# Turns of outputs, maxima and batch moved behind the first half of a group's maxima, ahead of its scores

## The edit

The steps turn_out, turn_batch, project and turn_max of a group are gathered in a list of their own, and put behind the first half of the group's maxima and ahead of its scores; before, they stood between the value matmuls and the maxima. Their order among themselves, the normalise steps, and the closing list of the last batch stay.

```diff
+        turned = []
         if previous and g == 2:
-            steps.append(("turn_out", 1, 1))
+            turned.append(("turn_out", 1, 1))
         if g == half + 2:
-            steps.append(("turn_out", 0, 0))
+            turned.append(("turn_out", 0, 0))
         if last and g == half + 4:
             steps.append(("normalise", 0))
         if project and g == 4:
             steps.append(("normalise", 1))
         if project and g in (6, 7):
-            steps.append(("turn_batch", g - 6))
+            turned.append(("turn_batch", g - 6))
         if project and g in (8, 9):
-            steps.append(("project", g - 8))
-        steps += [("turn_max", by, h) for h, (by, place) in enumerate(turns) if place == g and by <= ahead]
+            turned.append(("project", g - 8))
+        turned += [("turn_max", by, h) for h, (by, place) in enumerate(turns) if place == g and by <= ahead]
...
-        steps += now[:len(now) // 2]
+        steps += now[:len(now) // 2] + turned
         for x in range(PAIRS):
             steps.append(("scores", g, x))
         steps += now[len(now) // 2:]
```

## The program it belongs to

```python
x = x + attn_a(layernorm(x)); x = x + ffn(layernorm(x))
x = x + attn_b(layernorm(x)); x = x + ffn(layernorm(x))

# attn (a: causal mask, b: none; b has biases)
q, k, v = heads(x @ wq), heads(x @ wk), heads(x @ wv)   # 16 heads of 8
q, k = rope(q), rope(k)
att = softmax(q @ k.T * 8 ** -0.5)                       # 1024 x 1024 per head
y = merge_heads(att @ v) @ w_proj
```

## Baseline

| | before |
|---|---|
| median of 3 runs | 1621.99 us (1621.77 to 1622.64) |
| profiled execution, own time | 1626.04 us |
| its span | 1624.3 us |
| mean granted TensorE clock | 0.956 |
| PE busy | 1519.5 us (94%) |
| DVE busy | 1357.3 us (84%) |
| ACT busy | 1163.1 us (72%) |
| POOL busy | 287.2 us (18%) |

### Profiler output for the unedited kernel

How to read it: one execution, slowest core, us unless ns; L and a number is a source line. 1 busy time by engine, 2 the same in 40 slices (tenths; PEclk the granted TensorE clock), 3 DMA queues, 4 the chain that set the end, 5 groups by cost and what they waited for, 6 DMA issues and landing times. The chain is left out here.

```text
span 1624.3 us, 33833 instructions
## 1 busy us (share of the span) xinstructions
PE 1519.5 (94%) x11680; PEld 664.9 (41%) x11680; DVE 1357.3 (84%) x3342; ACT 1163.1 (72%) x2360; POOL 287.2 (18%) x545
## 2 busy tenths in 40 slices
PE   6689999999999899984999999999999999998998
PEld 3324444444444366752233333333333333334766
DVE  6788888888888268885999999999999999963787
ACT  4517777767767767754288887888788878886776
POOL 5712222222222211134002000000000000001110
PEclk9759999999999999987599999999999999998999
DMA  5431111211111000019441111111111111000000
GB/s 154 131 95 32 38 57 32 61 33 53 40 33 32 2 1 1 0 29 140 76 106 32 32 31 32 32 32 31 31 31 32 31 31 24 11 3 1 14 19 20
DMA packets 102278, 65.60 MB, mean 40 GB/s; under 512 B 63448, under 2 KB 87128, under 8 KB 102128
## 3 DMA queue, kind: packets, MB, share of 16 engines
q1 hardware_dynamic: 102128, 63.67, 17.7%
HBM read 46.06 MB, written 17.56 MB: 39 GB/s over the span
## 5 line engine op out<-in xcount | busy, mean ns | idle before, releaser
L1259 DVE TENSOR_REDUCE ab_maxima<-ab_psA 128x1 f32<-128x512 f32 x1024 | 632.6, 683 | 24.0 <-PE ab_psA L1314 20.5
L1217 ACT ACTIVATE ab_weights<-ab_psB 128x512 f32<-128x512 f32 x1024 | 528.4, 602 | 107.7 <-PE ab_psB L1365 107.5
L1217 ACT ACTIVATE aa_weights<-aa_psB 128x512 f32<-128x512 f32 (+1 forms) x640 | 303.3, 560 | 89.5 <-PE aa_psB L1365 89.1
L1365 PE MATMUL ab_psB<-Q,K 64*128 64x512 bf16 x2048 | 271.7, 377 | 0.1
L1387 PE MATMUL ab_psO<-ab_weights,ab_values 128*9 128x512 f32 x2048 | 267.8, 595 | 0.4 <-ACT ab_weights L1217 0.4
L1259 DVE TENSOR_REDUCE aa_maxima<-aa_psA 128x1 f32<-128x512 f32 (+2 forms) x384 | 226.3, 640 | 48.9 <-PE aa_psA L1314 47.8
L1314 PE MATMUL ab_psA<-K,Q 64*128 64x512 bf16 x1024 | 252.2, 396 | 14.8 <-DVE ab_maxima L1226 12.4
L1314 PEld LDWEIGHTS ab_psA<-K,Q 64*128 64x128 bf16 x1024 | 76.5, 93 | 277.0 <-DVE ab_maxima L1259 235.4
L1314 PE MATMUL aa_psA<-K,Q 64*128 64x512 bf16 (+3 forms) x768 | 181.4, 343 | 8.5 <-DVE aa_maxima L1259 1.3
L1365 PE MATMUL aa_psB<-Q,K 64*128 64x512 bf16 (+3 forms) x1536 | 171.4, 326 | 0.1
L1387 PE MATMUL aa_psO<-aa_weights,aa_values 128*9 128x512 f32 (+3 forms) x1536 | 154.3, 489 | 8.5 <-ACT aa_weights L1217 6.8
(11 more groups left out here) (155 smaller groups left out, 1537.4 us busy)
## 6 DMA issues: line engine op xcount, KB each, us to landing
Q<-q_parts_b SPq DMA_DIRECT2D x288, 32.0 KB
K<-k_parts_b SPq DMA_DIRECT2D x288, 32.0 KB
Q<-q_parts_a SPq DMA_DIRECT2D x64, 96.0 KB
K<-k_parts_a SPq DMA_DIRECT2D x64, 96.0 KB
q_parts_a<-qk_split SPq DMA_DIRECT2D x24, 128.0 KB, 2.4
k_parts_a<-qk_split SPq DMA_DIRECT2D x24, 128.0 KB, 2.4
q_parts_b<-qk_split SPq DMA_DIRECT2D x24, 128.0 KB, 2.8
k_parts_b<-qk_split SPq DMA_DIRECT2D x24, 128.0 KB, 3.3
```

What stands on the lines that cost most here:

```text
L1217: act.activation(weights[:, weight_slot(b, r, unit), 0:n], psB[:, at % SCORE_SLOTS, 0:n], ACT.Exp, scale=SCALE).then_inc(b_read, 1)
L1259: dve.tensor_reduce(maxima[:, s].rearrange("p (j t) h -> p j t h", t=KB)[:, j:j + pairs, qt, half:half + 1], bank[:, 0:pairs * n].rearrang ...
L1365: mm = pe.matmul(psB[:, slot, at:at + CHUNK - n0], span(K[q], n, e, x, P * kb, P), span(Q[q], n, e, x, CHUNK * h + n0, CHUNK - n0), start= ...
```

## Expected

The prediction took TensorE to bound both attention layers; +8 us in the second, +4 us in the first and 2 us given back summed to +10 us, 1632 us, range 1621 to 1642.

## On the chip

New time over old: 1.0044, so close to no change.

The median went from 1621.88 us (1621.45 to 1622.64, 4 runs) to 1631.09 us (1626.03 to 1632.04, 4 runs): ratio 1.0044, 95% interval 1.0028 to 1.0060, that is 4.5 to 9.7 us slower.

A forecast was written before the change was run, and what follows sets the result against it.

The forecast's parts named there:

- +8 us in the second attention: Second attention: nearly all 80 moved turns show an extra shape change of about 0.1 us each, 8 us slower.
- +4 in the first: First attention: smaller, uneven groups, some with few or no maxima ahead, and more waits hiding the cost; 4 us slower.
- -2 given back: VectorE gets its maxima before the turn; not being the bound, it gives back only 2 us for smoother slots.
- TensorE bounds both attentions; a turn costs its own time: Both attention layers: TensorE sets the pace, busy 159.59 of 160 us in the second; an output turn takes 0.59 us.
- One more change of matmul shape costs about 0.1 us: Each group: the turn splits maxima from scores, four shape changes instead of three, priced 0.16 - 0.07 = 0.09 us.
- VectorE's wait behind an output turn shrinks: Second attention: VectorE gets its maxima before the turn, so part of its 0.57 us wait goes.
- The strongest way to the other side: VectorE's 0.57 us waits at 64 output turns: a quarter returns as fewer TensorE stalls, 9 us, about 1613; faster given 0.16.

## Afterwards

### Why the prediction was right in its number and wrong in its cause

The forecast was 1632 us (1621 to 1642), slower by 10 us; measured were 1631.09 against 1621.88 us, slower by 4.5 to 9.7 us. The sum behind it was +8 us in the second attention, +4 in the first, -2 given back. The traces show -0.2 and +7.4, so the agreement of the totals is luck. Here a turn is a transpose on TensorE, of row maxima or of outputs, and a bank is one of the three in psA that hold products for the maxima until VectorE has reduced them.

- **The main cause.** In the first, causal attention, the turn of the second half's maxima (moved 15 times, in the first group of a quad) had filled time in which TensorE waited for VectorE to free a maxima bank. Moved behind that group's two maxima, it came after that wait. Scores and the next maxima started 0.35 us later, VectorE, which was behind there, ran dry for 0.23 us, and TensorE met the loss again as a wait one group later (that group went from 2.60 to 2.94 us). With this one turn moved alone the first attention took 441.02 us against 436.29 (+4.73 us) and the kernel 1628.58 against 1623.07 us. With all turns but this one moved it took 438.97 us (+2.68). With all turns moved, but this one to between the two maxima, inside the wait, it took 438.97 us as well.
- **TensorE bounds both attentions; a turn costs its own time.** This step failed for the first attention. TensorE was recorded busy 420.95 of 436.29 us there, but in the group that mattered its pace was set by free banks: the second maxima started when VectorE had freed one, at 195.18 us with the turn ahead of them and at 195.20 with it behind. The prediction counted waits there as something that hides cost, and put +4 us on this attention; moving work out of a wait does the opposite, and it grew by 7.4.
- **One more change of matmul shape costs about 0.1 us.** In the second attention the size was right: 0.32 us from maxima to an output turn, where scores followed after 0.23. In the first attention's first group it was 0.16 (0.27 us from maxima to the turn, 0.11 to scores before), and it shows there because it falls behind the wait. The Trainium skill says the same in kind ("TensorEngine Tiling (Array Packing)", Key Properties: changing the tiling mode drains the engine); the trace agrees that a change costs time, 0.09 us more here, and does not show what the engine does in it.
- **Nearly all of it, 8 us, shows in the second attention, and 2 us come back.** The cost was there, about 9.5 us over its 72 turns (the sum had 80); the 2 us given back was the term mis-sized, with 9.6 us measured. The turn leaves VectorE time to free a bank, so the group's second pair of maxima no longer waits: values follow it after 0.31 us instead of 0.40, and 0.68 in the groups with a batch turn or a projection. A group with an output turn takes 3.07 us against 3.05, and the 12 groups with batch steps are 0.11 us shorter each. With the second attention alone changed it took 649.88 us against 650.02, and the kernel 1622.85 against 1623.07 us, no difference beyond the noise.
- **VectorE's wait behind an output turn shrinks.** Right but small: 0.49 us instead of 0.57.
- **The strongest way to the other side: a quarter of those waits comes back, about 1613 us.** The stalls did come back, about 9.6 us of them in the second attention, and more at the second pair of maxima than in VectorE's wait behind an output turn, which shrank by 0.08 us. They only paid for the cost there, so no time was saved, and in the first attention one turn's move lost more.

Open: the other 2.68 us of the first attention were not taken apart by a run. In the timelines with that one turn put back they lie in two places. In each quad the group with the other turn of maxima is 0.10 us shorter (3.03 to 2.93) and the group behind it 0.21 us longer (2.59 to 2.80): here too the loss comes one group later. And each of the three stretches with batch turns and projections, between two copies of outputs, grew by 0.30 to 0.32 us (23.03 to 23.35 in the first). The timed difference of 9.2 us is 2 us more than the 7.2 us that the attentions show; that lies within its interval, and was not settled.

### What to carry to other kernels

Before work is moved on an engine that runs in order, look at the wait next to it: work that stood ahead of a wait for a buffer, or inside it, cost nothing more here, and behind the wait it cost its own 0.17 us and about as much again for a later start. A cost found in one place of a tight loop is not yet a loss: follow it to the next wait in the loop, which may shrink by as much. Where two executions differ by as much as the change outside the code that changed, compare the stages that were touched, not the spans.

### What the runs showed of the hardware

A stretch with the same instructions (in four of the runs one turn stands in another place) can differ by nearly as much as the change under study: between the two attentions the six profiled executions took 264.92, 258.17, 261.86, 262.73, 264.01 and 264.64 us (before, whole change, one turn moved, that turn back, second attention alone, turn between), at mean granted clocks of 0.86 to 0.89, the shortest at the highest clock. The attentions, at clock 1.00 throughout, repeated within 0.06 us where their order was the same in the first (436.29 and 436.23 us) and within 0.24 us in the second (650.02 and 650.26 us).
